# The rotation loop of a graph layer: empty columns left out of the powers, one own-row one-hot, a body unrolled twice

### What does this kernel compute?

```python
def _build_mat(rots, idx_i, idx_j, ndim):
    def step(mat, t):
        i, j, theta = t
        c = jnp.cos(theta)
        s = jnp.sin(theta)
        ri = mat[i]
        rj = mat[j]
        mat = mat.at[i].set(c * ri - s * rj)
        mat = mat.at[j].set(s * ri + c * rj)
        return (mat, None)
    mat0 = jnp.eye(ndim, dtype=rots.dtype)
    mat, _ = jax.lax.scan(step, mat0, (idx_i, idx_j, rots))
    return mat.T
...
xn = _layernorm(x, axis=-1)
x = x + _L0_gnn_ref(xn, edge_weight, src, dst) + _L0_mix_ref(xn[None], ...)[0]
x = x + _L0_ffn_ref(_layernorm(x, axis=-1)[None], ...)[0]
```

### What was edited?

- The parameters, the links `nxt`, N and the columns V get two buffers each, by the turn's parity; the copies `cur` and `parn` that POOL made are gone. The loop's body is written twice, for both parities, and the loop runs over pairs.
- `zrow` is two PE transposes of a broadcast column, in place of POOL's diagonal and a product with ones.
- Levels 4, 5 and 6 work without the first 16, 32 and 64 columns, in the products and in the copies.
- One one-hot of the write's own row (`own`, DVE) serves both R (after a multiplication on POOL) and the update of M; POOL's `FT` is gone. The factor that FT held is now the scale of ACT's copy to V.
- N + 1 is made on POOL instead of DVE.
- On DVE, `found` now holds the matrix as well, and the second `m_update` of a turn comes after `decoded` and `indices`.
- Constants are set in another order before the loop, and the number of turns is rounded to pairs.

```diff
-        vl = sb("vl", [P, 2]); zt = sb("zt", [P, 2]); pard = sb("pard", [P, 2, NPAR])
-        parn = sb("parn", [P, 2, NPAR])
-        nxt = sb("nxt", [P, 2, 5]); cur = sb("cur", [P, 2, 5])
-        zd = sb("zd", [P, 2, P]); zx = sb("zx", [P, 2, P])
+        par = [sb(f"par{b}", [P, 2, NPAR]) for b in X2]
+        nxt = [sb(f"nxt{b}", [P, 2, 5]) for b in X2]
+        zx = sb("zx", [P, 2, P])
+        q3 = sb("q3", [P, 3, P]); pred = [sb(f"pred{x}", [P, 3]) for x in X2]
...
-        PQ = [[sb(f"PQ{x}{h}", [P, 2, P]) for h in range(2)] for x in X2]
+        QP = [[sb(f"QP{x}{h}", [P, 2 * P]) for h in range(2)] for x in X2]
+        HI = sb("HI", [P, 2, 5 * P])
+        own = [[sb(f"own{b}{x}", [P, D]) for x in X2] for b in X2]
-        FT = [sb(f"FT{x}", [P, D]) for x in X2]
-        M = sb("M", [P, 2, D]); V = sb("V", [P, D + 1]); kp = sb("kp", [P, 2])
+        M = sb("M", [P, 2, D]); kp = sb("kp", [P, 2])
+        V = [[sb(f"V{b}{x}", [P, D + 1]) for x in X2] for b in X2]
...
+        LAST = LEVELS - 1
+
+        def power(x, k):
+            if k == LAST:
+                return None, HI[:, x, 4 * P:5 * P]
+            t = QP[x][k % 2][:, :] if k < 4 else HI[:, x, (k - 4) * 2 * P:(k - 3) * 2 * P]
+            return t[:, 0:P], t[:, P:2 * P]
+
+        def gap(k):
+            return 1 << k if k >= 4 else 0
+
+        def turns(eng, body):
+            cnt = eng.value_load(nrun[0:1, 0:1], min_val=1, max_val=wr.MOST)
+            with eng.Fori(0, cnt) as j:
+                for b in range(2):
+                    body(j * 2 + b, b)
+            return cnt * 2
 
...
+                def body(i, b):
+                    fetched(i + 2)
                     g.wait_ge(s_setup, i * 2 + 2); g.sem_inc(s_go, 1)
-                    g.tensor_copy(cur[:, :, :], nxt[:, :, :]).then_inc(s_cur, 1)
-                    g.wait_ge(s_pard, i + 2); g.sem_inc(s_go, 1)
-                    g.tensor_copy(parn[:, :, :], pard[:, :, :]).then_inc(s_par, 1)
-                    g.wait_ge(s_cur, i + 1)
-                    g.wait_ge(s_par, i + 2)
-                    g.wait_ge(s_zr, i + 1); g.sem_inc(s_go, 1)
-                    for x in X2:
-                        g.tensor_scalar(zd[:, x, :], ident[:, :], parn[:, x, Z:Z + 1], None, ALU.mult).then_inc(s_zd, 1)
-                    fetched(i + 2)
                     g.wait_ge(s_wts, i + 1); g.sem_inc(s_go, 1)
                     for x in X2:
-                        g.tensor_scalar(r1[:, :], rowk[:, :], cur[:, x, 0:1], cur[:, x, 2:3], ALU.is_equal, ALU.mult).then_inc(s_gc, 1)
-                        g.tensor_scalar(r2[:, :], rowk[:, :], cur[:, x, 1:2], cur[:, x, 3:4], ALU.is_equal, ALU.mult).then_inc(s_gc, 1)
-                        g.wait_ge(s_gc, i * 4 + 2 * x + 2); g.sem_inc(s_go, 1)
+                        g.tensor_scalar(r2[:, :], rowk[:, :], nxt[b][:, x, 1:2], nxt[b][:, x, 3:4], ALU.is_equal, ALU.mult).then_inc(s_gc, 1)
+                        g.wait_ge(s_own, i * 2 + (x + 1)); g.sem_inc(s_go, 1)
+                        g.tensor_scalar(r1[:, :], own[b][x][:, :], nxt[b][:, x, 4:5], None, ALU.mult).then_inc(s_gc, 1)
+                        g.wait_ge(s_gc, i * 4 + (2 * x + 2)); g.sem_inc(s_go, 1)
                         g.tensor_tensor(RR[x][:, :], r1[:, :], r2[:, :], ALU.add).then_inc(s_R, 1)
-                        g.wait_ge(s_R, i * 2 + x + 1); g.sem_inc(s_go, 1)
+                        g.wait_ge(s_R, i * 2 + (x + 2)); g.sem_inc(s_go, 1)
                     for x in X2:
-
-                        g.wait_ge(s_dl, i * 2 + (x + 1)); g.sem_inc(s_go, 1)
-                        g.tensor_scalar(FT[x][:, :], row1[:, :], cur[:, x, 4:5], None, ALU.is_equal).then_inc(s_FT, 1)
-                    g.wait_ge(s_FT, i * 2 + 4); g.sem_inc(s_go, 1)
-
...
+                        g.wait_ge(s_setup, i * 2 + (x + 3)); g.sem_inc(s_go, 1)
+                        g.wait_ge(s_sp, i * (2 * LEVELS) + (x + 1)); g.sem_inc(s_go, 1)
+                        g.tensor_tensor(NI[x][:, :], NN[1 - b][x][:, :], ident[:, :], ALU.add).then_inc(s_ni, 1)
+                for x in X2:
+                    g.wait_ge(s_setup, x + 1); g.sem_inc(s_go, 1)
+                    g.tensor_tensor(NI[x][:, :], NN[0][x][:, :], ident[:, :], ALU.add).then_inc(s_ni, 1)
+                turns(g, body)
...
+                def zrow(i, b, zx_done=None, vs_done=None):
+                    pe.wait_ge(s_par, i + 1)
+                    if zx_done is not None:
+                        pe.wait_ge(s_zx, zx_done)
+                        pe.wait_ge(s_vs, vs_done)
+                    for x in X2:
+                        last = pe.transpose(pv[:, D + x * P:D + (x + 1) * P], par[b][:, x, Z:Z + 1].to_broadcast([P, P]), ident[:, :])
+                    last.then_inc(s_zr, 1)
...
+                def level(x, i, b, k):
+                    if k == 0:
+                        pe.wait_ge(s_q, i * 2 + (x + 1))
+                        qk, pk = NT[x][:, :], NN[b][x][:, :]
+                    else:
+                        pe.wait_ge(s_p[x], i * LAST + k)
+                        qk, pk = power(x, k)
+                    z = gap(k + 1)
+                    if k < LAST - 1:
+                        put(pq[x][:, z:P], pk, qk[:, z:P])
+                        put(pq[x][:, P:2 * P - z], qk, pk[:, 0:P - z]).then_inc(s_lv, 1)
+                    elif k == LAST - 1:
+                        put(pq[x][:, 0:P - z], qk, pk[:, 0:P - z]).then_inc(s_lv, 1)
+                    if k:
+                        pe.wait_ge(s_st, i * (2 * LEVELS) + (2 * (k - 1) + x + 1))
+                        put(pst[x][:, gap(k):P], pk, ST[x][:, gap(k):P], start=False).then_inc(s_sp, 1)
+
+                def chain_v(x, i, b):
+
+                    pe.wait_ge(s_m, i * 2 + (x + 1))
+                    pe.wait_ge(s_wts, i + 1)
+                    pe.matmul(pv[:, 0:D], WT[:, x, 0, :], M[:, 0, :], start=True, stop=False)
+                    pe.matmul(pv[:, 0:D], WT[:, x, 1, :], M[:, 1, :], start=False, stop=True).then_inc(s_v, 1)
+
+                def chain_d(x, i, b):
+
+                    pe.wait_ge(s_vs, i * 2 + (x + 2))
+                    for r in range(2):
+                        last = pe.matmul(pd[r][:, 0:D + 1], own[1 - b][x][:, r * P:(r + 1) * P], V[1 - b][x][:, :], start=True, stop=True)
+                    last.then_inc(s_dl, 1)
...
+                def v_kept(x, i, b):
+                    a.wait_ge(s_v, i * 2 + (x + 1))
+                    a.activation(V[1 - b][x][:, 0:D], pv[:, 0:D], ACT.Copy, scale=V[1 - b][x][:, D:D + 1]).then_inc(s_vs, 1)
...
+                def power_kept(x, i, k):
+                    a.wait_ge(s_lv, i * (2 * LAST) + (2 * k + x + 1))
+                    z = gap(k + 1)
+                    if k == LAST - 1:
+                        out, src = HI[:, x, 4 * P:5 * P - z], pq[x][:, 0:P - z]
+                    elif k < 3:
+                        out, src = QP[x][(k + 1) % 2][:, z:2 * P - z], pq[x][:, z:2 * P - z]
+                    else:
+                        out, src = HI[:, x, (k - 3) * 2 * P + z:(k - 2) * 2 * P - z], pq[x][:, z:2 * P - z]
+                    a.activation(out, src, ACT.Copy).then_inc(s_p[x], 1)
...
-                def found(x, base):
-
-                    zrow = zx[:, x, :]
+                def found(x, i, b):
+
+                    base = i * 8 + 4 * x
+                    zrow, p, n = zx[:, x, :], par[b], nxt[b]
                     for k, q in enumerate((Z, QO, QL)):
-                        last = v.scalar_tensor_tensor(q3[:, k, :], zrow, parn[:, x, q:q + 1], zrow, ALU.is_lt, ALU.mult)
+                        last = v.scalar_tensor_tensor(q3[:, k, :], zrow, p[:, x, q:q + 1], zrow, ALU.is_lt, ALU.mult)
                     last.then_inc(s_dc, 1)
-                    v.wait_ge(s_dc, base + (5 * x + 1))
-                    v.tensor_reduce(pred[:, :], q3[:, :, :], AX.X, ALU.max).then_inc(s_dc, 1)
-                    v.wait_ge(s_dc, base + (5 * x + 2))
-                    v.tensor_tensor(nxt[:, x, 0:2], pred[:, 0:2], parn[:, x, FS:FO + 1], ALU.max)
-                    v.tensor_copy(nxt[:, x, 2:4], parn[:, x, CO:SO + 1])
-                    v.tensor_scalar(nxt[:, x, 4:5], pred[:, 2:3], parn[:, x, Z:Z + 1], parn[:, x, D1:D1 + 1], ALU.is_equal, ALU.mult).then_inc(s_dc, 1)
-                def matrix(x, base):
-
-                    zrow = zx[:, x, :]
-                    v.wait_ge(s_dc, base + (5 * x + 3))
-                    v.tensor_scalar(e1[:, :], zrow, nxt[:, x, 0:1], nxt[:, x, 2:3], ALU.is_equal, ALU.mult)
-                    v.tensor_scalar(e2[:, :], zrow, nxt[:, x, 1:2], nxt[:, x, 3:4], ALU.is_equal, ALU.mult).then_inc(s_dc, 1)
-                    v.wait_ge(s_dc, base + (5 * x + 4))
-                    v.tensor_tensor(NN[x][:, :], e1[:, :], e2[:, :], ALU.add).then_inc(s_dc, 1)
-                    v.wait_ge(s_dc, base + (5 * x + 5))
-                    v.tensor_tensor(NI[x][:, :], NN[x][:, :], ident[:, :], ALU.add).then_inc(s_setup, 1)
+                    v.wait_ge(s_dc, base + 1)
```

(191 more changed lines are left out.)

51 lines of the change are left out of this document (20 added, 31 removed).

### What does the profiler show before the change?

The page is one execution under the profiler, slowest core; times in us unless marked ns, Lnnn a source line. Parts: engine busy times, 40 slices in busy tenths (PEclk is TensorE's granted clock), DMA queues, the critical chain, the costliest instruction groups (busy, mean ns, idle before and its releaser), DMA issues. The chain is left out here.

```text
span 2503.2 us, 42482 instructions
## 1 busy us (share of the span) xinstructions
PE 2032.3 (81%) x13740; PEld 1343.2 (54%) x13740; DVE 1521.6 (61%) x3741; ACT 1129.9 (45%) x2930; POOL 882.0 (35%) x997
## 2 busy tenths in 40 slices
PE   2767888764588888888888699999995049999997
PEld 0222333321488888888887355555553026666665
DVE  5898888851688888888888355555554003444443
ACT  1645666673355555555555255555552012222221
POOL 1111111100677777777777000000000732333221
PEclk9889999988799999999999899999997569999998
DMA  2000000002300000000000111121110242222220
GB/s 84 23 21 25 27 28 28 26 31 111 130 0 0 0 0 0 0 0 0 0 0 0 42 50 50 52 58 56 52 42 25 77 149 72 78 85 85 73 69 7
DMA packets 69316, 103.87 MB, mean 41 GB/s; under 512 B 15560, under 2 KB 58253, under 8 KB 68439
## 3 DMA queue, kind: packets, MB, share of 16 engines
q1 hardware_dynamic: 48531, 71.97, 8.7%
q0 software_dynamic: 20672, 30.38, 4.3%
HBM read 57.48 MB, written 49.98 MB: 43 GB/s over the span
## 5 line engine op out<-in xcount | busy, mean ns | idle before, releaser
L957 ACT ACTIVATE st_F<-st_ps_s 125x512 f32<-125x512 f32 x400 | 206.6, 604 | 126.1 <-PE st_ps_s L895 126.1
L1248 ACT ACTIVATE at_F<-at_ps_s 128x500 f32<-128x500 f32 x400 | 202.7, 599 | 129.2 <-PE at_ps_s L1124 129.2
L301 ACT ACTIVATE PQ<-pq 128x256 f32<-128x256 f32 x552 | 202.2, 366 | 109.6 <-PE pq L239 46.6
L1618 PE MATMUL ex_y<-ex_w,ex_hT 128*128 128x256 f32 (+1 forms) x1024 | 227.5, 380 | 0.0
L243 PE MATMUL pss<-ST,PQ 128*128 128x128 f32 x1104 | 217.2, 284 | 0.0
L1608 PE MATMUL ex_h<-ex_XT,ex_w 128*128 128x465 f32 (+1 forms) x512 | 211.1, 573 | 1.7 <-DMA ex_w<-in_w 1.7
L1618 PEld LDWEIGHTS ex_y<-ex_w,ex_hT 128*128 128x128 f32 (+1 forms) x1024 | 187.4, 185 | 32.5 <-issue 3.2
L1694 DVE TENSOR_TENSOR ex_yo<-ex_y,ex_b 128x256 f32<-128x256 f32 x64 | 27.2, 424 | 265.2 <-PE ex_y L1618 264.3
L303 ACT ACTIVATE ST<-pss 128x128 f32<-128x128 f32 x644 | 177.4, 276 | 13.8 <-PE pss L243 7.8
L1090 POOL TENSOR_TENSOR at_xs<-at_xs,aw_bp 125x512 f32<-125x512 f32 x25 | 31.9, 1277 | 430.3 <-DMA at_xs<-in_x 430.3
L237 PE MATMUL pq<-PQ 128*128 128x128 f32 x920 | 177.7, 275 | 0.0
(11 more groups left out here) (352 smaller groups left out, 4950.4 us busy)
## 6 DMA issues: line engine op xcount, KB each, us to landing
ex_w<-in_w SPq DMA_DIRECT2D x16, 1024.0 KB, 9.6
write_rows<-st_big SPq DMA_DIRECT2D x1, 7812.5 KB
ex_xr<-expert_rows SPq DMA_DIRECT2D x8, 903.0 KB
st_xs<-in_x POOLq DMA_DIRECT2D x50, 125.0 KB, 2.4
xT_tiles<-st_XK POOLq DMA_DIRECT2D x50, 125.0 KB, 2.4
at_xT<-xT_tiles SPq DMA_DIRECT2D x25, 250.0 KB
at_xs<-in_x SPq DMA_DIRECT2D x25, 250.0 KB
x_rows<-x SPq DMA_DIRECT2D x25, 250.0 KB
```

The costliest lines, as they stand in the source:

```text
L301: a.activation(PQ[x][(k + 1) % 2][:, 0:w, :].rearrange("p a b -> p (a b)"), pq[x][:, 0:w * P], ACT.Copy).then_inc(s_p[x], 1)
L957: a.activation(F[g][h][0:T, :], S[h][0:T, :], ACT.Square).then_inc(a_sq, 1)
L1248: a.activation(F[n % 2][h][:, :, :].rearrange("p g t -> p (g t)"), S[h][:, 0:2 * TW], ACT.Square).then_inc(a_sq, 1)
L1618: last = pe.matmul(p_y[n % 2][0:m, 0:C], hT[:, f, j * P:j * P + m], w2s[:, b, f, :], start=(f == 0), stop=(f == FC - 1))
```

### How fast was the old version?

| | us |
|---|---|
| median of 3 runs | 2507.13 |
| lowest, highest | 2505.25, 2510.55 |
| the profiled execution's own time | 2504.91 |
| its span | 2503.2 |
| PE busy | 2032.3 (81%) |
| DVE busy | 1521.6 (61%) |
| ACT busy | 1129.9 (45%) |
| POOL busy | 882.0 (35%) |

### What did the forecast say?

The turn was to close through M's second update: DVE 12.45 us plus M's way, 14.6 us, 1.0 less than before. Over 46 turns that saves 46 us: 2460 us, 8 in 10 between 2434 and 2484.

### What happened to the run time?

Change in run time: -1.4%.

The changed kernel took 2472.0 us (median of 4 runs, 2469.22 to 2476.98) against 2508.15 us for the kernel before beside it; the ratio is 0.9859, 95% interval 0.9838 to 0.9879. It is faster by 1.4%, some 36 us.

A forecast was written before the change was run, and what follows sets the result against it.

The forecast's parts named there:

- The main cause of the gain: Loop's closing way, DVE decode to search: 4.33 us through POOL, PE and ACT; the change takes POOL out of it.
- What closes the turn after: End of DVE's list: M's second update closes the turn, then PE reads M, ACT copies V and zx, DVE searches.
- The way from M to the search: From PE's load of M over ACT's copies to DVE's search: 2.15 us taken, 2.06 in the trace before.
- DVE's part up to the update of M: DVE's list in a turn: 11.28 + 1.87 - 1.00 + 0.3 = 12.45 us.
- Both N + 1 leaving DVE: DVE's list loses both additions of N+1: 1.00 us less a turn, at 501 ns each.
- the own rows and the dearer link column: On DVE before M's second update: they add some 0.3 us a turn.
- The indices: On DVE, behind the decode: formerly beside the way through POOL, they come onto the closing path, 1.87 us more.
- DVE operations that run slow: DVE operations slowed by POOL's additions beside them: would only shrink the gain; no size given.
- wait a whole turn in their own buffer: The decoded parameters, double-buffered, wait a whole turn, so POOL's copy and diagonal leave the closing way; no separate size.
- The powers without their empty columns: PE's levels: about an eighth of their columns saved, near 1 us a turn, paying almost nothing because PE has slack.
- The end and the start of the loop: Outside the turns: the loop's shorter start may give one or two us more.
- The way to the other side: Doubled loop body outgrows fetch storage, turns wait for code: 2 us a turn ends near 2550 us; slower 0.06.

### Why was the prediction right, and where its terms were off?

The prediction was 2460 us, 2434 to 2484, faster with a chance of 0.91; 2472.0 was measured, 36 us less than before.

**The main cause of the gain, right.** I had said that a turn closed on the way from DVE's decode over POOL's copy and diagonal to PE's zrow and back to DVE's search, and that the change takes POOL out of it. With only zrow made by two PE transposes of the decoded column, and everything else as before, the kernel took 2416.7 us, 91 us less than before, and the turn fell from 15.61 to 13.67 us. POOL's part in that way is the main cause of the gain: from decode to search it was 4.33 us with it and 2.59 without.

**What closes the turn after, right.** I had said that M's second update would close the turn, because the indices now stand before it on DVE. PE's weight loads idle for it in the trace, 0.8 us a turn. Moving just this update behind the decode and the indices, in the kernel with the transposed zrow, cost some 63 us (2416.7 to 2481.0), and the turn rose by 1.36 us. So the change as a whole gave back most of what its best part had gained. With these two parts alone a kernel stands at 2481.0 us; all the other parts together brought the last 9 us. Of these only N + 1 on POOL and the powers without their empty columns were undone by themselves; the own rows, the second buffers and the doubled body were not. Moving the update to the front in the changed kernel brought 22 us (2450.3).

**The way from M to the search, right:** 2.15 us said, 2.05 measured.

**DVE's part up to the update of M, too small:** 12.45 us said, 12.70 measured, 0.25 us x 46 = 11.5 us of the 12 that were missed. (The shorter way gave 4.6 back, and the loop's start and end and the base took some 5.) I added up how far each DVE instruction starts ahead of the next one, over the turns between 700 and 1300 us. Two terms of the sum were off. Both N + 1 leaving DVE had been booked at 1.00 us, by their recorded durations; but they had held the list up for 0.85 us, since the next instruction starts before their recorded end:

```profile
1007.60 0.53 DVE L344 TENSOR_TENSOR NI<-N,ident 128x128 f32<-128x128 f32 x1
1008.05 0.87 DVE L326 SCALAR_TENSOR_TENSOR q<-zx,parn 128x128 f32<-128x128 f32 x3
...
1011.38 0.47 DVE L344 TENSOR_TENSOR NI<-N,ident 128x128 f32<-128x128 f32 x1
1011.78 0.21 DVE L351 TENSOR_SCALAR kp<-pd 128x1 f32<-128x1 f32 x2
```

And "the own rows and the dearer link column add some 0.3" took 0.45: the own row with the column of V 0.50, the links 0.05 less than before. The indices took 1.78 instead of the 1.87 booked.

The rest was booked at nothing and came near nothing by luck. The comparisons for N took 0.40 us less a turn than before, as POOL held them less. The decode took 0.18 more and waited 0.16 for N before it began; the turn's first search took 0.07 more. The decode's share comes from the change itself, for N + 1 is now POOL's, and one of the decode's instructions ends 0.02 us behind it in every turn; it took 0.22 us before:

```profile
1019.42 0.46 POOL L192 TENSOR_TENSOR NI<-N,ident 128x128 f32<-128x128 f32 x1 [1.00 <-DVE N L369]
1019.43 0.47 DVE L420 SCALAR_TENSOR_TENSOR par<-got,lane 128x2 f32<-128x2 f32 x1
```

DVE operations that run slow, which I had named and called small, do vary the turns. DVE's second comparison for N takes 0.34 us alone and 0.83 when POOL's addition of R falls on it. Turns of 15.08 and 14.42 us alternate, and the trace shows no stop between them but other durations: 1.31 us for the first three searches and 0.83 for that comparison in the long turn, 0.87 and 0.49 in the short one. For the comparison the cause is POOL: it ends 0.08 us behind POOL's addition in the long turn and 0.08 us behind POOL's multiplication of the own row in the short one. For the searches, which ran beside POOL's comparison in both turns, it stays open.

**N + 1 on POOL, right:** put back on DVE it cost 30 us (2502.1), 0.69 us of DVE's part in a turn, against the 1.00 booked. It took 396 ns on the mean there, and 0.29 us undisturbed.

**The parameters "wait a whole turn in their own buffer", wrong in reason.** The next turn's zrow still reads what was decoded last, as before. It is free of the decode by 1.8 us (1005.74 to 1007.52), since the decode stands ahead of indices and update on DVE. With M's update put in front of the decode in the changed kernel, PE waited for the decode again in 11 of 28 turns, for up to 0.4 us, and the mean turn was 14.46 us.

**The powers without their empty columns, right that they give nothing, wrong in that they'd save PE near 1 us.** With all columns put back the kernel took 2470.6 us. PE's stretch with these levels was 4.81 us at full width and 4.70 without the empty columns.

**The end and the start of the loop.** I had hoped for one or two us more from the start. The first turn's second update of M came 0.24 us later and the loop's end took 2.6 us longer, at a granted clock of 0.59 where it had been 1.00.

**The way to the other side, code that no longer stays near the engines, didn't come:** DMA moved next to nothing in the loop in the trace of the changed kernel either (0 GB/s, a busy share of 0.01, from 690 to 1300 us), and no turn shows a stop at the loop's edge. The two kernels whose body is not doubled and whose zrow is transposed have turns all alike (13.67 and 15.03 us); whether the doubled body has a part in the alternation wasn't tried.

### What carries over to other kernels?

In a loop that several engines pass around, write down the closed ways, each as "DVE's result X, then the way to the next start", with both lengths; the turn is the longest of them, and a change is worth only the distance to the second. Test the parts of a bundle one at a time against that list: here one part gave 91 us and the place of one call took some 63 back. Price an instruction by how far the next one starts behind it, and not by its recorded duration: both N + 1 had durations of 1.00 us and held the list for 0.85. What others wait for goes first on a full engine's list; work that only a later turn needs, as the indices here, goes after it.

### What did the runs show of the hardware?

- Fewer than 128 columns made an fp32 product hardly cheaper here. From 900 to 1300 us, groups by form (count, busy us, mean ns) of the changed kernel:

```profile
L201 PE MATMUL pq<-HI 128*128 128x96 f32 x216 | 31.8, 270 | 0.0
...
L201 PE MATMUL pq<-HI 128*128 128x64 f32 x112 | 19.3, 254 | 0.0
```

and at full width:

```profile
L201 PE MATMUL pq<-HI 128*128 128x128 f32 x328 | 54.4, 275 | 0.0
```

Half the columns took 254 instead of 275 ns, and the stream of load and product kept its pace. Each of them loads 128 columns of weights. The Trainium skill, "TensorE: Matmul & The Clock Gate", section "Back-to-back issue gap", says that in a stream of loads and products both set the spacing; the stretch of 4.70 against 4.81 us agrees.

- POOL's addition of two SBUF operands holds a DVE comparison that begins with it or during it. The changed kernel, 1000 to 1026 us:

```profile
1002.61 0.73 POOL L187 TENSOR_TENSOR R<-r 128x256 f32<-128x256 f32 x1 [0.18 <-POOL r L185]
1002.79 0.63 DVE L366 TENSOR_SCALAR e<-zx,nxt 128x128 f32<-128x128 f32 x1
1003.34 0.34 DVE L367 TENSOR_SCALAR e<-zx,nxt 128x128 f32<-128x128 f32 x1
```

The comparison ends at 1003.42, 0.08 us behind POOL's addition at 1003.34; the next one, alone, takes 0.34. In the turn after it, the second comparison began 0.02 us ahead of the addition, took 0.83 us and ended 0.08 us behind it (1014.12 and 1014.04); the first one (1013.04, 0.34 us), well under way when the addition began, was not held. In the kernel before, the addition fell on the second comparison of every chunk (801 ns on the mean, the first 344), and all 76 of them from 700 to 1300 us ended 0.08 or 0.09 us behind it. A DVE addition (N) that met POOL's took 0.69 to 0.79 us instead of 0.29 and ended 0.15 us behind it, in the kernel with the transposed zrow and M's update late. The Trainium skill, "GPSIMD Engine Reference", section "1. Specifications", says that GpSimd shares its SBUF interfaces with VectorE, with contention for DVE operations of two SBUF inputs or in a mode with two ports. That DVE's end follows POOL's agrees; which of the two the comparison is, with one matrix and two columns as inputs, no run shows. That N ran 0.91 us beside a POOL comparison, and 0.29 beside others of the same kind, this doesn't explain, and it stays open.
- The granted clock shows in PE's products at once. In the changed kernel it was 1.00 from 655 to 1334.54 us and 0.50 from there to the end of the matrix, and four products of 257 columns took 2.08 us instead of 1.13.
